# TensorE's wait for the identity moved behind the fused product, and two orders changed at the opening of the second attention

**Profiler page.** How to read it: one execution, slowest core, us unless ns; L and a number is a source line. 1 busy time by engine, 2 the same in 40 slices (tenths; PEclk the granted TensorE clock), 3 DMA queues, 4 the chain that set the end, 5 groups by cost and what they waited for, 6 DMA issues and landing times. The chain is left out here.

```text
span 2020.6 us, 28729 instructions
## 1 busy us (share of the span) xinstructions
PE 1719.3 (85%) x11008; PEld 894.4 (44%) x11008; DVE 1493.9 (74%) x2347; ACT 1278.4 (63%) x1123; POOL 320.2 (16%) x314
## 2 busy tenths in 40 slices
PE   6899999899988899898999997769589999766883
PEld 4444433333433333333333434435267888543441
DVE  5778897887887888888988885846369999385432
ACT  5679989788899899798898983326312222241431
POOL 1100000000000000000000000155133331014864
PEclk9999999999999999999999998789789999877876
DMA  7433425234333344345444544957535553394875
GB/s 274 165 136 108 180 90 193 85 135 145 138 109 112 128 141 136 117 158 163 135 131 146 154 123 144 302 164 237 184 113 144 158 151 100 115 315 139 147 131 73
DMA packets 168185, 304.10 MB, mean 151 GB/s; under 512 B 15537, under 2 KB 75313, under 8 KB 158834
## 3 DMA queue, kind: packets, MB, share of 16 engines
q1 hardware_dynamic: 149106, 252.46, 37.6%
q0 software_dynamic: 18944, 49.82, 10.9%
HBM read 197.70 MB, written 104.53 MB: 150 GB/s over the span
## 5 line engine op out<-in xcount | busy, mean ns | idle before, releaser
L566 ACT ACTIVATE aa_probs<-aa_ps_scores 128x2048 f32<-128x2048 f32 (+1 forms) x320 | 519.8, 1624 | 161.0 <-PE aa_ps_scores L857 155.0
L572 ACT ACTIVATE aa_probs<-aa_probs 128x2048 f32<-128x2048 f32 (+1 forms) x320 | 527.8, 1650 | 0.0
L716 DVE TENSOR_TENSOR aa_total<-aa_total,aa_probs 128x2048 f32<-128x2048 f32 (+3 forms) x256 | 487.4, 1904 | 50.3 <-ACT aa_probs L572 42.7
L853 PE MATMUL aa_ps_scores<-aa_qk 32*128 32x512 f32 (+3 forms) x2560 | 327.1, 581 | 77.3 <-ACT aa_probs L566 75.7
L875 PE MATMUL aa_ps_context<-aa_probs,aa_v 128*32 128x512 f32 (+3 forms) x2560 | 301.6, 543 | 11.0 <-DVE aa_probs L697 10.9
L853 PEld LDWEIGHTS aa_ps_scores<-aa_qk 32*128 32x128 f32 x2560 | 101.1, 185 | 239.3 <-ACT aa_probs L566 176.3
L525 POOL TENSOR_TENSOR aa_rstd<-aa_veps,aa_half 128x1 f32<-128x1 f32 x48 | 37.0, 771 | 1051.3 <-DVE aa_veps L620 1051.3
L875 PEld LDWEIGHTS aa_ps_context<-aa_probs,aa_v 128*32 128x32 f32 x2560 | 50.7, 108 | 186.2 <-issue 127.5
L788 PE MATMUL aa_ps_shared<-aa_xT_hi,aa_w_hi 128*128 128x512 f32 x256 | 117.7, 460 | 16.9 <-DVE aa_xT_lo L653 13.5
L697 DVE TENSOR_TENSOR aa_probs<-aa_probs,aa_until 128x512 f32<-128x512 f32 x128 | 87.3, 682 | 45.8 <-ACT aa_probs L572 45.8
L677 DVE RECIPROCAL aa_inverse<-aa_inverse 128x128 f32<-128x128 f32 x128 | 116.5, 933 | 0.0
(11 more groups left out here) (219 smaller groups left out, 2839.7 us busy)
## 6 DMA issues: line engine op xcount, KB each, us to landing
aa_xT_hi<-turned_rows_hi SPq DMA_DIRECT2D x28, 1024.0 KB, 4.9
aa_xT_lo<-turned_rows_lo SPq DMA_DIRECT2D x28, 1024.0 KB, 7.3
aa_rows<-in_x SPq DMA_DIRECT2D x64, 256.0 KB, 3.4
parts<-f_x_in SPq DMA_DIRECT2D x12, 896.0 KB, 4.8
values<-aa_v_out SPq DMA_DIRECT2D x32, 256.0 KB, 2.1
turned_rows_hi<-aa_xT_hi SPq DMA_DIRECT2D x8, 1024.0 KB, 4.5
turned_rows_lo<-aa_xT_lo SPq DMA_DIRECT2D x8, 1024.0 KB, 7.7
contexts_hi<-aa_ctx_hi SPq DMA_DIRECT2D x32, 256.0 KB, 2.5
```

The lines of the kernel that those rows point to most:

```text
L566: nc.scalar.activation(probs[:, u % RP, :, left:], ps_s[:, :, left:], ACT.Tanh, scale=1.0 / (SQRT_HD * CAPPED)).then_inc(tanh_done, 1)
L572: nc.scalar.activation(at, at, ACT.Exp, scale=CAPPED).then_inc(exp_done, 1)
L716: nc.vector.tensor_tensor(acc[:, :, left:], before[:, :, left:], probs[:, u % RP, :, left:], ALU.add).then_inc(summed, 1)
L853: nc.tensor.matmul(ps_s[:, h, left:], qk[rows_h, 1, keys], qk[rows_h, 0, queries], start=True, stop=False)
```

**Timings so far.**

| what | value |
|---|---|
| time, median of 3 runs | 2025.82 us (2024.37 to 2026.14) |
| profiled execution: its own time / its span | 2022.48 us / 2020.6 us |
| granted TensorE clock, mean over the span | 0.934 |
| TensorE / VectorE / ScalarE / GpSimd busy over the span | 85% / 74% / 63% / 16% |
| root of tile 0 on GpSimd (L1715) | starts 1468.80, takes 0.72 us; VectorE idled 0.91 us for it |
| statistics of tile 0 end; WQ's low plane before it | 1468.65; 1459.58, taking 2.29 us |
| normalising tile 0, then WK's low plane, end | 1471.29; 1473.49 |
| WV's load issued (L1666) | 1461.90 |
| first projection starts (L1973) | 1482.29 |

**Task.**

```python
def _L0_attn_b_ref(x, weight_qkv, weight_out):
    L, N, E, H = (512, 2, 512, 16)
    DH = E // H
    SCALE = DH ** (-0.5)
    l, n, e = x.shape                      # 2, 2048, 512
    qkv = jnp.einsum('lne,fe->lnf', x, weight_qkv)
    q, k, v = jnp.split(qkv, 3, axis=-1)
    ...
    causal = jnp.tril(jnp.ones((l, l), dtype=bool))
    ...                                    # softmax over one or two positions
    out = jnp.einsum('nhlm,mnhd->lnhd', attn, v).reshape(l, n, e)
    return jnp.einsum('lne,fe->lnf', out, weight_out)

x = x + _L0_attn_a_ref(_layernorm(x), ...)
x = x + _L0_ffn_ref(_layernorm(x), ...)
x = x + _L0_attn_b_ref(_layernorm(x), L0_attn_b_weight_qkv, L0_attn_b_weight_out)
x = x + _L0_ffn_ref(_layernorm(x), ...)
```

**Modification.** The identity is loaded before the first tokens and weights; VectorE adds the shares of tile 0 and takes its statistics before it makes WQ's low plane; TensorE waits for the identity after the fused product.

```diff
             sp.dma_start(home[:], parts["home"]).then_inc(where_in, 16)
             sp.dma_start(share[:], parts["share"]).then_inc(where_in, 16)
+            sp.dma_start(ident[:], w["ident"]).then_inc(consts_in, 16)
             load(0)
             load_w(WQ)
             load_w(WK)
-            sp.dma_start(ident[:], w["ident"]).then_inc(consts_in, 16)
             load(1)
             load_w(WV)
             load(2)
@@ vector
+            measure(0)
             split_w(WQ)
-            measure(0)
             normalise(0)
             split_w(WK)
@@ tensor
         def _(pe):
-            pe.wait_ge(consts_in, 16)
...
             fuse()
+            pe.wait_ge(consts_in, 16)
             for kind in range(KINDS):
                 turn_x(0, kind)
```

**Estimate beforehand.** With the product early, VectorE's chain behind the gathered rows was to bound the opening: 3.5 us less 0.4 (stall) less 1.0 (clock) is about 2.1 us, so 2023.7 us from 2025.8, range 2020.3 to 2026.5.

**Effect.** Run time stayed within half a per cent, down by 0.17%.

| | before | after |
|---|---|---|
| time, median (20 runs each) | 2025.21 us (2021.45 to 2030.71) | 2022.34 us (2016.36 to 2025.18) |
| ratio after/before, 95% interval | | 0.9983 (0.9977 to 0.9989), about 3.4 us |
| profiled execution: its own time / its span | 2022.48 / 2020.6 us | 2016.36 / 2014.4 us |
| granted clock over the span | 0.934 | 0.935 |

The kernel is 0.17% faster. The profiled span fell by 6.2 us, but not all of that is the change's: the profiled execution of the kernel after is the fastest of its 20, the barrier in front of attention B was passed 1.70 us earlier (1448.47 against 1450.17), in code that nobody touched, and another 1.6 us came behind the stage. Each position is from one profiled execution; the last row is VectorE's last addition in attention B.

A forecast was written before the change was run, and what follows sets the result against it.

The forecast's parts named there:

- the product starts some 13.5 us earlier, and that the end does not gain this: Opening of attention B: fused product starts near 1450.3, not 1464.05, ending 13.5 us earlier; VectorE, idle only 4.97 us, becomes the limit.
- WQ's low plane, moved behind the shares, gives something back: VectorE's opening: the 2.29 us plane moves behind tile 0's shares, partly filling the 0.91 us wait for the reciprocal root.
- a 0.8 us stall: Tile 0's root on GpSimd: if VectorE's large subtraction holds GpSimd up, the root comes late and 0.8 us goes; half deducted.
- the fused low planes start 3.5 us earlier, less 0.4 for the stall: VectorE's fused low planes start at 1475.0 instead of 1478.46, 3.5 us earlier, less 0.4 for half the doubtful stall.
- TensorE's low clock costs about 1 us more at the transposes and the first projections: TensorE, idle from 1464 to the transposes and again before the projections, begins these slow, costing about 1 us more.
- the gain is carried rigidly to the end of the stage: Rest of attention B after the opening: the gain of about 2.1 us stays unchanged.
- The way to a slower time: WV's load, issued near 1471 instead of 1461.9, lands after two projections; value projection waits, about 2028 us; slower 0.06.

**Why the prediction was right, and which of its steps were off.**

The forecast was 2023.7 us from 2025.8, a gain of 2.1 us or 0.1%; measured were 2.9 us between the medians and 3.4 us (2.2 to 4.7) by the ratio. The direction, the mechanism and the range held. The cost of the clock did not come where it was expected, and the gathered rows came earlier than counted. Below, times "after the barrier" are counted from GpSimd's first instruction behind the barrier at which attention B starts, each from one profiled execution.

**The main cause.** The fused product does not read the identity, yet stood behind a wait for it; the identity's load was queued behind tokens and weights and released TensorE only 13.9 us after the barrier. With either edit to the identity alone the first projection starts about 5 us earlier: 4.7 with only the wait moved (2020.7 us, ratio 0.9979), 5.2 with only the load moved ahead (2019.6 us, ratio 0.9974). Between VectorE's start on the shares and the first projection lay 18.32 us before; they are 13.39 and 13.40 with either edit alone, 13.39 with both and VectorE's old order, and 15.29 with the whole change. So the identity gives 4.9 us once, and VectorE's new order takes back 1.9.

**The forecast that the product starts some 13.5 us earlier, and that the end does not gain this: held.** It started 13.84 us earlier after the barrier. (The 13.4 us that were counted for the product end at the start of its last matmul; to its end it took 13.75 us before and 13.30 after, and nothing waited for that.) VectorE idled 4.97 us before the fused low planes; that slack, and not the 13.84 us, was to be had. From 13.8 to 27.8 us after the barrier, where TensorE had worked before, VectorE is now busy for 13.21 of the 14 us. With tile 0's shares left out, the changed kernel's first projection moves 2.84 us further ahead, the old kernel's by 0.11: the limit had gone from TensorE to VectorE's chain behind the gathered rows. What then allowed no more than these 2.84 us was GpSimd, which issues tile 1's gathers before tile 0's root.

**The forecast that WQ's low plane, moved behind the shares, gives something back: held, at 1.9 us where about 1.8 was counted.** The moved plane takes 2.29 us, of which the forecast let 0.91 hide the wait for the root, and it added half of a 0.8 us stall. GpSimd's root stretched from 0.72 to 2.62 us beside the plane and ended 0.58 us after it, so VectorE idled 0.62 us behind the plane. With the order put back in the changed kernel, normalising starts 5.58 us after the shares and not 7.48, and the first projection starts 2.05 us earlier (2019.5 us, ratio to the kernel before 0.9972, where the whole change has 0.9983; the intervals of the two overlap, so the size is from the traces). The order was therefore a cost of 1.9 us inside a change that gained. The trace of the kernel before had both halves of it: the plane ran at 9.41 us after the barrier, when VectorE had nothing else to do, and the rows came at 13.80.

The Trainium skill, page "SBUF — State Buffer", section "Who interferes with whom", says that a VectorE instruction with two inputs in SBUF contends with a GpSimd instruction that reads SBUF, and that whichever issues second is blocked. By that rule the root, issued 0.25 us after the plane, is held until the plane ends; the trace agrees (plane to 1468.67, root to 1469.25, which is 0.58 us behind it, where the root alone takes 0.72).

**The forecast that the fused low planes start 3.5 us earlier, less 0.4 for the stall: 3.63 measured.** The order cost 1.9 us, about as counted, but the gathered rows were there 0.47 us sooner, which the forecast did not count. Over six profiles they came 13.18 to 14.35 us after the barrier, with no relation to when WV's load was issued. The three with the identity's load first have 13.18, 13.33 and 13.55, the three with it late 13.80, 14.02 and 14.35; so the 0.47 us may belong to that edit or to scatter, and six single profiles do not settle which.

**The forecast that TensorE's low clock costs about 1 us more at the transposes and the first projections: this step failed.** From the first projection to the first product of the scores are 7.48 us before and 7.46 after, at a granted clock of 0.77 and 0.78. In both, a part of this stretch ran at half clock, the lower of the clock's two levels; before, too, TensorE had idled for 3.01 us ahead of it. From the fused low planes to the first projection, the difference is 0.13 us (3.83 and 3.96), though the four transposes ahead of it took 0.63 us before and 1.09 after. Further on, the stretch from tile 1's first transposes to the first total (VectorE's addition that makes the first half of tile 0's output) took 7.64 us before, at a granted clock of 0.64, and 7.18 after, at 0.69, and with it the lead grew from 3.5 to 3.97 us. A loss of 1.07 us came later, between tiles 2 and 3. The windows of before, of after and of the kernel with only the identity's load moved, at 14 to 19 and at 21 to 25 us after the first total (the columns are busy time of TensorE, its weight loads, VectorE, ScalarE and GpSimd, then the granted clock, DMA share and GB/s), first of the kernel before:

```profile
1519.87:1524.87 5.00, 3.53 (x12) 3.04 (x13) 4.50 (x13) 0.00 (x0) 3.76 (x5) 0.66 0.46 121
1526.87:1530.87 4.00, 3.36 (x16) 2.69 (x17) 3.93 (x9) 1.30 (x2) 0.00 (x0) 1.00 0.28 93
```

then of the kernel after:

```profile
1514.20:1519.20 5.00, 3.42 (x16) 2.57 (x16) 4.50 (x13) 0.00 (x0) 3.76 (x5) 1.00 0.38 118
1521.20:1525.20 4.00, 3.74 (x11) 2.87 (x12) 3.93 (x9) 1.30 (x2) 0.00 (x0) 0.57 0.24 94
```

and of the kernel with only the load moved:

```profile
1514.67:1519.67 5.00, 3.42 (x16) 2.57 (x16) 4.50 (x13) 0.00 (x0) 3.75 (x5) 1.00 0.43 125
1521.67:1525.67 4.00, 3.36 (x16) 2.69 (x17) 3.93 (x9) 1.30 (x2) 0.00 (x0) 1.00 0.27 88
```

All three kernels run the same work there. Before, the half clock fell in the first window; TensorE's wait for VectorE before the next transposes shrank to 0.86 us, where it is 2.18 in the third kernel, and tile 3 followed tile 2 in 15.74 us. After, it fell in the second window, behind which TensorE no longer waits, and the step took 16.81 us. In the third it did not fall in either, and the step took 15.73. The two kernels with the wait moved and VectorE's old order, with and without the load moved, had the late dip, and steps of 16.70 us with it moved and 16.73 without; so had the changed kernel without tile 0's shares (16.64). Of the four kernels that keep the wait in its old place only the one with VectorE's order changed alone had it (16.82, in its slowest execution). Whether an execution gets the late dip through the shift of the opening or by chance is open: each kernel has one profile. From the fused low planes to the end of the stage the lead fell from 3.63 to 2.86 us, by 0.77. That this is near the 1.0 us deducted is luck, since the loss did not come where or for the reason that the forecast gave.

**The forecast that the gain is carried rigidly to the end of the stage: held but for that step.** The lead was 3.97 us at tiles 0 to 2, 2.90 at tile 3 and 2.86 at the end of the stage, behind 12 more tiles.

**The way to a slower time, that WV's load, issued late, makes the value projection wait: did not happen.** It was issued 20.2 us after the barrier instead of 11.7, but WV's low plane was begun at 31.42 us after the barrier, 3.2 earlier than before, and behind the same 1.11 us of idle time.

**What to carry to other kernels.**

When an engine waits at the head of its program, ask whether the first work reads what is waited for; and where a small load holds an engine, look at what stands before it in the queue. Then count the gain from the idle time of the next engine (here 4.97 us), not from the wait that vanishes (13.9 us). Do not move work out of an engine's free time into its chain because it seems less urgent: WQ's low plane was free while the gathered rows were in flight, and cost 1.9 us behind them.

**What was not expected of the hardware.**

A large subtraction of VectorE (128x2048, both inputs in SBUF) made what GpSimd did beside it take more than three times as long: the root of 128x2 elements went from 0.72 to 2.62 us, and the issue of a gather from 0.95 to 3.04 us. The second is in the kernel before, too. That the stall outlasted the subtraction, by 0.58 us for the root, left VectorE idle for 0.62 us behind it.

The same stretch of instructions, 21 to 25 us after the first total, ran at a granted clock of 1.00 in the kernel before, 0.57 in the kernel after and 1.00 in the one with only the load moved, with TensorE busy for 3.53, 3.42 and 3.42 of the 5 us in the window ahead of it. In these three a dip cost about 1 us or nothing, by the stretch on which it fell; in the execution with VectorE's order changed alone two steps together took 2.8 us more than in the kernel before. That is as large as the smallest effects asked about here, and it makes single profiles poor judges of them.
